# First layer norm and value projection of a two-layer transformer: two phases, or one program

## Chip, core, metric

One core of a Trainium2 chip runs the whole kernel. The metric is the device time of one execution in microseconds (us). The kernel before was run three times: median 1577.65 us (1577.35 to 1579.54).

## What is computed

x is 2 x 1024 x 256 in f32. The reference adds four blocks to x in turn; each takes a layer norm of x first:

```
x = x + cross_attention_0(ctx_1024, layernorm(x), mask, g1, b1, g2, b2, Wq, Wkv, Wout)
x = x + experts(layernorm(x), ...)
x = x + cross_attention_1(layernorm(x), ctx_1024, ctx_1024, mask, ...)
x = x + quantised_ffn(layernorm(x), ...)
```

In the first block the keys and values come from both a context of 77 rows per batch element and the normed x (1024 rows). Of it this document needs the norm, twice over with a gain and a bias, and the values:

```
ln_lat = layer_norm(latents, g2, b2)          # latents = layernorm(x)
xn     = layer_norm(ctx, g1, b1)
kv     = concatenate([xn, ln_lat], axis=1) @ Wkv   # 256 -> 2 x 1024
k, v   = split(kv, 2, axis=-1)
```

## The kernel before

x is held as 16 tiles of 128 rows by 256, transposed it is two k-tiles of 128 features by 2048 columns. Products are made from two parts: a high part of every operand (type fp32r) and a low part, the difference; high x high, high x low and low x high are added up in PSUM. A `Block` holds one program for each engine, ordered by semaphores; between blocks all engines meet at a barrier, and semaphores are cleared (L45).

**norm_phase** (n1, L66) is the first block. SyncE's queue (SP) loads x in four groups of four tiles, the identity, the norm's parameters, the context, then the value weights (`wv_raw`) and the columns of Wq and Wk (`ctx_wraw`, two transfers each). VectorE takes statistics (L154, L158), and normalises (L170) group by group, with the statistics of the next group ahead of the normalising of this one; behind the first group come the context's statistics and the zeroing of ct (L186), behind the second the context's normalising. TensorE turns two tiles at a time into one of four PSUM banks (`ptr`, L256: four transposes a bank, eight banks in all; the context's at L263). ScalarE takes the root of the variance (L204), and empties each bank twice with gain and bias (L217): into yt in f32, into the high part yh; behind bank 3 it makes ct (L239). POOL makes the low part yl = yt - yh of each bank (L141). VectorE splits the context last (L191, L193).

**value_phase** (L275) is the second block. VectorE splits the value weights (cast L327, difference L329). ScalarE copies the two parts of a tile of yh and yl into small operands `zs` (L355, L356), which TensorE uses as stationary operands: 12 matmuls of 512 columns a tile (two halves of 1024 columns, two k-tiles, three products, L390), for 16 tiles of x and two of context. VectorE copies one half out of PSUM (L337, L345), ScalarE the other (L366, L377), into one of two buffers `vs`; SP stores it to `v_scratch` in HBM (L302, L307), and the same buffer is copied to again when the store has landed. These are loops of two tiles an iteration. POOL meanwhile splits the columns of Wq and Wk (L318, L320), which the attention takes from the start (L605).

The attention block follows (L438), then experts, the second attention, a norm by the same norm_phase (n4, with statistics ready), and the quantised feed-forward. The change touches n4 only in the form of the function.

Of the kernel before, what the change touches and what calls it, by code (L numbers as in the profile page):

```python
# [16 lines left out]
ds = bass.ds  # L17

P = 128
B = 2  # L20
# [45 lines left out]
def norm_phase(nc, tag, x, ident, yt, yh, yl, prefetch, load=None, twice=None, stats=None):  # L66
# [4 lines left out]

    with ExitStack() as stack:
        al = Alloc(nc, stack, tag)
# [3 lines left out]
        taken = stats is not None  # L80
        stats = stats if taken else al.sb("stats", [P, SLOTS, 6])
# [3 lines left out]
        ptr = [al.ps(f"ptr{i}", [P, KT, 2 * P]) for i in range(4)]  # L85
        eps_set = al.sem("eps_set")
        stats_done = al.sem("stats_done")
# [4 lines left out]
        ident_in = al.sem("ident_in")  # L92
        x_in = [al.sem(f"x_in{g}") for g in range(4)]
# [3 lines left out]
        par_in = al.sem("par_in")  # L97
# [5 lines left out]
        if twice:  # L103
            ctx_dram, ctx_h, ctx_l, par_dram = twice
            c_in = al.sb("c_in", [P, B, D])
            cn = al.sb("cn", [P, B, D])
            par = al.sb("par", [P, 4, KT])
            ct = al.sb("ct", [P, KT, B, CP])
            pct = al.ps("pct", [P, KT, B, CP])
# [3 lines left out]
        BANKS = NT // 2  # L113

        @block.sync
        def _(sp):
            if load:
                x_dram, ident_dram = load
                for g in range(GROUPS):
                    tiles = slice(g * GT % (NT // B), g * GT % (NT // B) + GT)  # L120
                    sp.dma_start(x[:, g * GT:(g + 1) * GT, :],
                                 x_dram[g * GT // (NT // B)].rearrange("(t p) d -> p t d", p=P)[:, tiles, :]
                                 ).then_inc(x_in[g], 16)
                    if g == 0:
                        sp.dma_start(ident[:, :], ident_dram).then_inc(ident_in, 16)
            if twice:
                sp.dma_start(par[:, :, :], par_dram).then_inc(par_in, 16)
                sp.dma_start(c_in[0:C, :, :], ctx_dram.rearrange("b s d -> s b d")).then_inc(par_in, 16)
            for dst, src, sem in prefetch:
                sp.dma_start(dst, src).then_inc(sem, 16)  # L130
            if twice:
                sp.wait_ge(par_in, 32)

        if yh is not None:
            @block.gpsimd
            def _(pool):

                for bank in range(BANKS):
                    pool.wait_ge(yh_done, bank + 1)
                    cols = slice(bank * 2 * P, (bank + 1) * 2 * P)  # L140
                    nc.gpsimd.tensor_tensor(yl[:, :, cols], yt[:, :, cols], f32(yh[:, :, cols]), ALU.subtract)  # L141

        @block.vector
        def _(dve):
# [4 lines left out]
            def moments(src, rows, slot, first, count):  # L149

                nonlocal tiles
                if not taken:
                    for t in range(count):
                        nc.vector.bn_stats(stats[0:rows, slot + t, :], src[0:rows, first + t, :]).then_inc(stats_done, 1)  # L154
                    tiles += count
                    dve.wait_ge(stats_done, tiles)
# [17 lines left out]
            if load:  # L174
                dve.wait_ge(x_in[0], 16)
            moments(x, P, 0, 0, GT)
            for g in range(GROUPS):
                if g + 1 < GROUPS:
                    if load:
                        dve.wait_ge(x_in[g + 1], 16)  # L180
                    moments(x, P, (g + 1) * GT, (g + 1) * GT, GT)
                normalise(y, x, P, g * GT, g * GT, GT, z_done)
                if twice and g == 0:
                    dve.wait_ge(par_in, 32)
                    moments(c_in, C, CONTEXT, 0, B)
                    nc.vector.memset(ct[:, :, :, :], 0.0).then_inc(cpad, 1)  # L186
                if twice and g == 1:
                    normalise(cn, c_in, C, CONTEXT, 0, B, c_ready)
            if twice:
                dve.wait_ge(ct_done, KT)  # L190
                nc.vector.tensor_copy(ctx_h[:, :, :, :], ct[:, :, :, :]).then_inc(ctx_split, 1)  # L191
                dve.wait_ge(ctx_split, 1)
                nc.vector.tensor_tensor(ctx_l[:, :, :, :], ct[:, :, :, :], f32(ctx_h[:, :, :, :]), ALU.subtract)  # L193

        @block.scalar
        def _(act):
            rounds = 0

            def root(rows, slot, count):
# [3 lines left out]
                second = twice and slot < CONTEXT  # L203
# [4 lines left out]
            def leave(bank):  # L208

                act.wait_ge(turned, bank + 1)  # L210
                cols = slice(bank * 2 * P, (bank + 1) * 2 * P)
                for dst in (yt, yh):
                    if dst is None:
                        continue
                    if twice:
                        for k in range(KT):
                            last = nc.scalar.activation(dst[:, k, cols], ptr[bank % 4][:, k, :], ACT.Identity,  # L217
                                                        bias=par[:, 3, k:k + 1], scale=par[:, 2, k:k + 1])
                    else:
                        last = nc.scalar.activation(dst[:, :, cols], ptr[bank % 4][:, :, :], ACT.Copy)  # L220
                    last.then_inc(yt_done if dst is yt else yh_done, 1)
# [4 lines left out]
            if twice:  # L226
                act.wait_ge(par_in, 32)
                root(C, CONTEXT, B)
            for g in range(GROUPS):
                if g + 2 < GROUPS:  # L230
                    root(P, (g + 2) * GT, GT)
                leave(2 * g)
                leave(2 * g + 1)
                if twice and g == 1:

                    act.wait_ge(cturned, 1)
                    act.wait_ge(cpad, 1)
                    for k in range(KT):
                        nc.scalar.activation(ct[:, k, :, 0:C], pct[:, k, :, 0:C], ACT.Identity,  # L239
                                             bias=par[:, 1, k:k + 1], scale=par[:, 0, k:k + 1]).then_inc(ct_done, 1)  # L240

        @block.tensor
        def _(pe):
            if load:
                pe.wait_ge(ident_in, 16)
            for g in range(BANKS):

                pe.wait_ge(z_done, 2 * g + 2)
                if g >= 4:

                    pe.wait_ge(yt_done, g - 3)
                    if yh is not None:
                        pe.wait_ge(yh_done, g - 3)
                for i in range(2):
                    for k in range(KT):
                        last = pe.transpose(ptr[g % 4][:, k, i * P:(i + 1) * P],  # L256
# [8 lines left out]

H0, DH = 16, 64  # L270
INNER = H0 * DH
# [2053 lines left out]
```

## Time and profile before

| | |
|---|---|
| median of three runs | 1577.65 us |
| the profiled execution | 1580.72 us |
| its span | 1578.9 us |
| PE busy | 1337.8 us (85%) |
| DVE busy | 978.9 us (62%) |
| ACT busy | 688.1 us (44%) |
| POOL busy | 705.8 us (45%) |
| DMA | 38.31 MB, mean 24 GB/s |

The profile records one execution. PE is TensorE's matmuls, PEld its weight loads, DVE is VectorE, ACT is ScalarE, POOL is GpSimd, SP the queue of SyncE; PEq is the sequencer of TensorE. Matmuls overlap, so the start-to-start distance tells their rate, and not the duration of one. A row of the timeline gives start, duration (for xN of all N together), engine, line, operation, output and inputs, and in brackets the idle time before it with what ended it. A granted clock of 1.00 is 2.4 GHz on TensorE, 0.50 is 1.2 GHz; over a stretch it is a mean. 1 per cent of the span is 15.8 us; the two phases that change take the first 92 us.

### The profile page before, as it was taken

The numbers are of one execution on the slowest core, as the hardware profiler recorded it, in microseconds if no ns is written. First come the engines' busy times: TensorE is split into PE (matmuls) and PEld (weight loads), VectorE is DVE, ScalarE is ACT, GpSimd is POOL, SyncE is SP. The second block draws the span as 40 slices with busy tenths as digits, with TensorE's granted clock in tenths as the row PEclk, the third lists the DMA queues.
The fourth block names the chain that finished last, engine by engine and source line by source line (L and its number), as shares of the span: only waits on it lengthen the run. The fifth ranks groups of instructions, "written<-read, shape, count | busy, mean of one in ns | idle before, by whom it ended". The sixth has DMA issues, their size and how long they took to land. (4 is left out here: it accounts for less than half of the span.)

```text
span 1578.9 us, 24751 instructions
## 1 busy us (share of the span) xinstructions
PE 1337.8 (85%) x8338; PEld 830.5 (53%) x8349; DVE 978.9 (62%) x1751; ACT 688.1 (44%) x930; POOL 705.8 (45%) x323
## 2 busy tenths in 40 slices
PE   2969999999999999999999999979996676689008
PEld 2845555555555555555555555547665554468008
DVE  5255566565565566656556656563886689466884
ACT  4414434444343444443444434345553433347653
POOL 3205766757667577576676666632001332100100
PEclk9979999999999999999999999989997778889559
DMA  4430000000000000000000000032003000000001
GB/s 145 173 112 1 15 1 14 14 14 0 14 14 0 14 14 0 14 14 5 9 14 14 0 14 0 0 106 74 1 1 93 1 1 1 1 0 0 0 0 54
DMA packets 38111, 38.31 MB, mean 24 GB/s; under 512 B 2606, under 2 KB 34714, under 8 KB 38068
## 3 DMA queue, kind: packets, MB, share of 16 engines
q1 hardware_dynamic: 38068, 37.75, 7.3%
q8 instruction: 25, 0.41, 0.1%
q14 instruction: 18, 0.15, 0.0%
HBM read 26.49 MB, written 11.12 MB: 24 GB/s over the span
## 5 line engine op out<-in xcount | busy, mean ns | idle before, releaser
L590 POOL TENSOR_TENSOR att_acc<-att_acc,att_probs 128x1024 f32<-128x1024 f32 (+1 forms) x224 | 531.3, 2372 | 85.2 <-ACT att_probs L638 44.8
L694 DVE TENSOR_REDUCE att_mx<-att_side 128x1 f32<-128x512 f32 x528 | 339.2, 686 | 84.5 <-PE att_side L784 83.4
L638 ACT ACTIVATE att_probs<-att_sc 128x1024 f32<-128x1024 f32 x256 | 261.7, 1025 | 224.7 <-PE att_sc L825 215.7
L833 PE MATMUL att_po<-att_probs,att_v 128*64 128x512 f32 (+1 forms) x1152 | 268.4, 601 | 0.0
L585 POOL TENSOR_TENSOR att_acc<-att_probs 128x1024 f32<-128x1024 f32 x32 | 76.6, 2393 | 242.0 <-ACT att_probs L638 242.0
L833 PEld LDWEIGHTS att_po<-att_probs,att_v 128*64 128x64 f32 (+1 forms) x1152 | 74.2, 136 | 143.2 <-issue 133.3
L720 DVE SCALAR_TENSOR_TENSOR res_x<-att_side,att_o_inv,res_x 128x256 f32<-128x256 f32 x264 | 115.6, 479 | 35.7 <-PE att_side L813 25.4
L825 PE MATMUL att_sc<-att_qh,att_kh 64*128 64x512 f32 (+1 forms) x576 | 126.5, 434 | 5.1 <-ACT att_probs L638 3.3
L784 PE MATMUL att_side<-att_kh,att_qh 64*128 64x512 f32 x528 | 122.8, 461 | 6.5 <-DVE att_mx L694 5.4
L825 PE MATMUL att_sc<-att_qh,att_kl 64*128 64x512 f32 (+1 forms) x576 | 115.5, 396 | 0.0
L825 PE MATMUL att_sc<-att_qm,att_onesr 64*128 64x512 f32 (+1 forms) x576 | 114.6, 392 | 0.0
L825 PE MATMUL att_sc<-att_ql,att_kh 64*128 64x512 f32 (+1 forms) x576 | 114.4, 392 | 0.0
L2229 PE MATMUL ffn_pm<-ffn_wt_h,res_yh 128*128 128x256 f32 x96 | 28.5, 296 | 74.1 <-DVE res_yl L2176 74.1
L640 ACT ACTIVATE att_probs<-att_sc,att_mcol 77x1024 f32<-77x1024 f32 x32 | 35.5, 1109 | 112.9 <-PE att_sc L825 112.9
L813 PE MATMUL att_side<-att_wop,att_o_raw 64*128 64x256 f32 x528 | 79.9, 397 | 5.4 <-DVE res_x L720 3.8
L825 PEld LDWEIGHTS att_sc<-att_qh,att_kh 64*128 64x128 f32 (+1 forms) x576 | 53.3, 180 | 53.5 <-issue 44.5
L784 PEld LDWEIGHTS att_side<-att_kh,att_qh 64*128 64x128 f32 x528 | 50.3, 186 | 57.8 <-DVE att_mx L694 51.8
L1532 POOL TENSOR_TENSOR nar_pr<-nar_pr,nar_tot 128x1232 f32<-128x1232 f32 x16 | 36.0, 2247 | 88.3 <-DVE nar_tot L1693 88.3
L1966 POOL PARTITION_ALL_REDUCE ffn_scale<-ffn_peak x5 | 2.2, 435 | 161.9 <-DVE ffn_peak L2096 130.0
L780 PE MATMUL att_side<-res_yh,att_wh 128*128 128x512 f32 x136 | 62.1, 457 | 14.2 <-ACT att_wl L605 10.4
L1130 ACT ACTIVATE moe_hidden<-moe_pup 128x512 bf16<-128x512 f32 (+1 forms) x96 | 50.0, 594 | 46.9 <-PE moe_pup L1367 46.9
L714 DVE RECIPROCAL att_o_inv<-att_side 128x8 f32<-128x8 f32 x33 | 6.9, 208 | 101.3 <-PE att_side L807 101.3
(308 smaller groups left out, 2447.7 us busy)
## 6 DMA issues: line engine op xcount, KB each, us to landing
v_scratch<-val_vs SPq DMA_DIRECT2D x16, 512.0 KB
att_v<-v_scratch SPq DMA_DIRECT2D x16, 512.0 KB
moe_raw<-w_upT SPq DMA_DIRECT2D x2, 1408.0 KB
res_x<-x SPq DMA_DIRECT2D x4, 512.0 KB, 6.4
moe_raw<-w_downT SPq DMA_DIRECT2D x2, 1024.0 KB, 7.5
out<-res_x SPq DMA_DIRECT2D x4, 512.0 KB, 2.9
att_qm<-att_maxrow SPq DMA_DIRECT2D x66, 2.0 KB
wv_raw<-L_xattn_Wkv SPq DMA_DIRECT2D x1, 1024.0 KB
```

Of the source, the lines that this page charges most:

```text
L585: nc.gpsimd.tensor_tensor(a[:, :, :], probs[(j * NKT) % PSLOTS][:, :, :], slot[:, :, :], ALU.add).then_inc(acc_done, 2)
L590: nc.gpsimd.tensor_tensor(a[0:rows, :, :], a[0:rows, :, :], slot[0:rows, :, :], ALU.add).then_inc(acc_done, 1)
L638: nc.scalar.activation(dst, src, ACT.Exp).then_inc(exp_done, 1)
L694: nc.vector.tensor_reduce(mx[:, 4 * head + tile, half:half + 1], bank[:, :], AX.X, ALU.max).then_inc(side_done, 1)
L720: last = nc.vector.scalar_tensor_tensor(out=x[:, tile + at, :], in0=bank[:, at * D:(at + 1) * D], scalar=o_inv[:, 4 * head + local + at:4 ...
L780: last = pe.matmul(bank[:, 0:w], wt[:, k, s, :], rhs, start=(m == 0), stop=(m == 5))
L784: last = pe.matmul(bank[:, :], qh[unit % 2][rows, tile * P:(tile + 1) * P], kh[kslot][rows, half * TB:(half + 1) * TB], start=True, stop=True)
L813: last = pe.matmul(bank[:, tile * D:(tile + 1) * D], o_raw[rows, local * P:(local + 1) * P], wop[rows, :], start=(tile == 0), stop=True, s ...
L825: last = pe.matmul(dst[0:rows, h, :], kk[rows_of[h], cols], qq[rows_of[h], :], start=(m == 0), stop=(m == 3))
L833: last = pe.matmul(po[rows_of[h], :], v[j // 2][0:rows, t, rows_of[h]], pr[0:rows, h, :], start=(t == 0), stop=(t == NKT - 1), skip_group_ ...
L1130: nc.scalar.activation(hidden[n % 2][0:HR[i], i, :], pup[i][0:HR[i], :], ACT.Relu).then_inc(relu_done, 1)
L1532: nc.gpsimd.tensor_tensor(p, p, tot[n % 2][:, :].unsqueeze(2).to_broadcast([P, H1, C]), ALU.mult).then_inc(norm_done, 1)
```

## The change

norm_phase (for n1) and value_phase become one function, norm_and_values_phase, with one block. norm_phase stays for n4, without its options.

- The barrier between them goes, the operands `zs` with their copies too: TensorE takes columns of yh and yl themselves. A tile's values wait for the high and low part of its own bank.
- VectorE splits the value weights after the normalising of groups 0, 1 and the context, ahead of the statistics of groups 2 and 3 (which now both stand ahead of the normalising of group 2). The copies of values stand behind all of it and the context's split.
- TensorE: turns 0 to 3, the context's, values 0 and 1, turns 4 and 5, values 2 and 3, turns 6 and 7, then values 4 to 17. Three banks `ptr` in place of four (and PSUM is full).
- ScalarE: the roots of groups 2 and 3 behind banks 0 to 3 and ct; its copies of values in between.
- POOL splits Wq and Wk behind all eight low parts.
- All loops are written out.

```diff
@@ VectorE
+            dve.wait_ge(x_in[0], 16)
             moments(x, P, 0, 0, GT)
+            dve.wait_ge(x_in[1], 16)
+            moments(x, P, GT, GT, GT)
+            normalise(y, x, P, 0, 0, GT, z_done)
+            dve.wait_ge(par_in, 32)
+            moments(c_in, C, CONTEXT, 0, B)
+            nc.vector.memset(ct[:, :, :, :], 0.0).then_inc(cpad, 1)
+            normalise(y, x, P, GT, GT, GT, z_done)
+            normalise(cn, c_in, C, CONTEXT, 0, B, c_ready)
+            dve.wait_ge(w_in, 16)
+            nc.vector.tensor_copy(wh[:, :, :], raw[:, :, :]).then_inc(w_split, 1)
+            dve.wait_ge(w_split, 1)
+            nc.vector.tensor_tensor(wl[:, :, :], raw[:, :, :], f32(wh[:, :, :]), ALU.subtract).then_inc(w_split, 1)
+            for g in range(2, GROUPS):
+                dve.wait_ge(x_in[g], 16)
+                moments(x, P, g * GT, g * GT, GT)
+            for g in range(2, GROUPS):
                 normalise(y, x, P, g * GT, g * GT, GT, z_done)
+            dve.wait_ge(ct_done, KT)
+            nc.vector.tensor_copy(ctx_h[:, :, :, :], ct[:, :, :, :]).then_inc(ctx_split, 1)
+            dve.wait_ge(ctx_split, 1)
+            nc.vector.tensor_tensor(ctx_l[:, :, :, :], ct[:, :, :, :], f32(ctx_h[:, :, :, :]),
+                                    ALU.subtract).then_inc(ctx_split, 1)
+            for n in range(TILES):
+                leave(n)
@@ a copy of values out of PSUM (VectorE's; ScalarE's move(n) likewise for the other half)
+            def leave(n):
+                rows = rows_of_tile(n)
+                dve.wait_ge(mm_done, n + 1)
+                if n >= 2:
+                    dve.wait_ge(stored[n % 2], n // 2 * 16)
+                nc.vector.tensor_copy(vs[n % 2][0:rows, 0:TB], pv[n % 2][0][0:rows, :]).then_inc(v_dve, 1)
@@ ScalarE
             root(P, 0, GT)
             root(P, GT, GT)
+            act.wait_ge(par_in, 32)
+            root(C, CONTEXT, B)
+            leave(0)
+            leave(1)
+            leave(2)
+            leave(3)
+            act.wait_ge(cturned, 1)
+            act.wait_ge(cpad, 1)
...
+            root(P, 2 * GT, GT)
+            root(P, 3 * GT, GT)
+            move(0)
+            move(1)
+            leave(4)
+            leave(5)
+            move(2)
+            move(3)
+            leave(6)
+            leave(7)
+            for n in range(4, TILES):
+                move(n)
@@ POOL
+            for bank in range(BANKS):
+                pool.wait_ge(yt_done, bank + 1)
+                pool.wait_ge(yh_done, bank + 1)
+                cols = slice(bank * 2 * P, (bank + 1) * 2 * P)
+                nc.gpsimd.tensor_tensor(yl[:, :, cols], yt[:, :, cols], f32(yh[:, :, cols]),
+                                        ALU.subtract).then_inc(yl_done, 1)
+            pool.wait_ge(wqk_in, 16 * 4)
...
@@ TensorE
+            def values(n):
+                rows = rows_of_tile(n)
+                if n < NT:
+                    pe.wait_ge(yh_done, n // 2 + 1)
+                    pe.wait_ge(yl_done, n // 2 + 1)
+                    high, low = (z[:, :, n * P:(n + 1) * P] for z in (yh, yl))
+                else:
+                    pe.wait_ge(ctx_split, 2)
+                    high, low = (z[:, :, n - NT, 0:C] for z in (ctx_h, ctx_l))
+                if n >= 2:
+                    pe.wait_ge(v_act, n - 1)
+                    pe.wait_ge(v_dve, n - 1)
...
+            for bank in range(4):
+                turn(bank)
+            pe.wait_ge(c_ready, B)
...
+            pe.wait_ge(w_split, 2)
+            values(0)
+            values(1)
+            turn(4)
+            turn(5)
+            values(2)
+            values(3)
+            turn(6)
+            turn(7)
+            for n in range(4, TILES):
+                values(n)
```

## Rows read from the trace of the kernel before

**Rows 1.** Waits, 28 to 93 us: total, times, longest (us).
```profile
PE val_pv L390 <- DVE val_wl L329: 11.4, 1, 11.4
```

**Rows 2.** Stretches: length, busy time of each engine (instructions), granted clock, DMA, GB/s.
```profile
36.87:87.75 50.88, 50.84 (x216) 40.54 (x216) 11.76 (x18) 18.72 (x46) 14.25 (x4) 1.00 0.42 170
87.75:92.33 4.58, 0.00 (x0) 0.00 (x0) 0.68 (x1) 0.59 (x1) 0.00 (x0) 0.89 0.24 80
92.33:120.60 28.27, 16.40 (x55) 10.44 (x55) 18.35 (x41) 5.06 (x10) 2.20 (x5) 0.66 0.28 78
```

**Rows 3.** Timeline from the last low part to the first value matmul.
```profile
30.74 1.26 POOL L141 TENSOR_TENSOR res_yl<-yt,res_yh 128x512 fp32r<-128x512 f32 x1 [0.56 <-ACT res_yh L217]
...
32.96 1.23 DVE L327 CAST val_wh<-wv_raw 128x2048 fp32r<-128x2048 f32 x1 [7.96 <-PEq L45]
...
34.22 2.29 DVE L329 TENSOR_TENSOR val_wl<-wv_raw,val_wh 128x2048 fp32r<-128x2048 f32 x1
...
36.87 0.77 PE L390 MATMUL val_pv<-val_wh,val_zs 128*128 128x512 f32 x1 [11.45 <-DVE val_wl L329]
```

**Rows 4.** Timeline of PE: early value matmuls (one or two a row), the last.
```profile
37.43 0.63 PE L390 MATMUL val_pv<-val_wl,val_zs 128*128 128x512 f32 x1
37.86 1.05 PE L390 MATMUL val_pv<-val_wh,val_zs 128*128 128x512 f32 x2
...
40.29 0.63 PE L390 MATMUL val_pv<-val_wh,val_zs 128*128 128x512 f32 x2
...
87.32 0.39 PE L390 MATMUL val_pv<-val_wh,ctx_l 128*77 128x512 f32 x1
```

**Rows 5.** Timeline of DVE in the norm, 12 to 18 us.
```profile
12.86 1.34 DVE L154 BATCH_NORM_STATS2 n_stats<-res_x 128x6 f32<-128x256 f32 x4
...
14.53 0.15 DVE L167 RECIPROCAL n_rstd<-n_rstd 128x4 f32<-128x4 f32 x1
14.71 1.38 DVE L170 TENSOR_SCALAR n_y<-res_x,n_mv,n_rstd 128x256 f32<-128x256 f32 x4
...
16.20 0.73 DVE L170 TENSOR_SCALAR n_cn<-n_c_in,n_mv,n_rstd 77x256 f32<-77x256 f32 x2
16.85 1.40 DVE L154 BATCH_NORM_STATS2 n_stats<-res_x 128x6 f32<-128x256 f32 x4
```

**Rows 6.** DMA: issue of the Wq columns on SP, and size and time to landing.
```profile
5.39 1.43 SPq L130 DMA_DIRECT2D ctx_wraw<-L_xattn_Wq  x2
```
```profile
ctx_wraw<-L_xattn_Wq SPq DMA_DIRECT2D x1, 1024.0 KB, 10.7
```

**Rows 7.** Timeline of ACT in the norm.
```profile
12.71 0.30 ACT L204 ACTIVATE n_rstd<-n_mv,n_eps 77x2 f32<-77x2 f32 x1 [3.47 <-DVE n_mv L158]
...
14.85 1.00 ACT L217 ACTIVATE yt<-n_ptr,n_par 128x256 f32<-128x256 f32 x2
...
15.75 1.02 ACT L217 ACTIVATE res_yh<-n_ptr,n_par 128x256 fp32r<-128x256 f32 x2
```

**Rows 8.** Timeline of DVE and POOL side by side, at 17 to 20 and at 1216 us.
```profile
16.85 1.27 POOL L141 TENSOR_TENSOR res_yl<-yt,res_yh 128x512 fp32r<-128x512 f32 x1 [16.42 <-ACT res_yh L217]
...
18.66 1.26 POOL L141 TENSOR_TENSOR res_yl<-yt,res_yh 128x512 fp32r<-128x512 f32 x1 [0.54 <-ACT res_yh L217]
18.76 1.32 DVE L170 TENSOR_SCALAR n_y<-res_x,n_mv,n_rstd 128x256 f32<-128x256 f32 x1
...
1215.64 0.74 DVE L1651 TENSOR_TENSOR nar_vb<-nar_vt,nin_head 128x616 f32<-128x616 f32 x1
...
1216.30 1.89 DVE L1651 TENSOR_TENSOR nar_vb<-nar_vt,nin_head 128x616 f32<-128x616 f32 x1
```

**Rows 9.** Timeline of PE in the experts' phase: transposes among matmuls.
```profile
1058.25 1.04 PE L1276 MATMUL moe_pw<-res_ident,moe_y 128*128 128x128 f32 x8
1059.04 0.47 PE L1290 MATMUL moe_pout<-res_yh,moe_gate_h 128*8 128x512 f32 x1
```

**Rows 10.** Groups of instructions, 25 to 90 us: busy, mean ns, idle before.
```profile
L337 DVE COPY val_vs<-val_pv 128x512 f32<-128x512 f32 x16 | 11.1, 692 | 35.4 <-PE val_pv L390 35.4
```

More of the change, by code:

```diff
@@ new lines, in _ @@
+        @block.tensor
+        def _(pe):
+            for bank in range(BANKS):
+                pe.wait_ge(z_done, 2 * bank + 2)
+                if bank >= 4:
+                    pe.wait_ge(yt_done, bank - 3)
+                for i in range(2):
+                    for k in range(KT):
+                        last = pe.transpose(ptr[bank % 4][:, k, i * P:(i + 1) * P],
+                                            y[:, 2 * bank + i, k * P:(k + 1) * P], ident[:, :])
+                last.then_inc(turned, 1)
@@ L113, in norm_phase, with rows_of_tile @@
         BANKS = NT // 2
+        TILES = NT + B
+        def rows_of_tile(n):
+            return P if n < NT else C
         @block.sync
         def _(sp):
[L117 to L125, printed above, removed]
@@ L151, in moments @@
                 nonlocal tiles
[L152 to L156, printed above, removed]
+                for t in range(count):
+                    nc.vector.bn_stats(stats[0:rows, slot + t, :], src[0:rows, first + t, :]).then_inc(stats_done, 1)
+                tiles += count
+                dve.wait_ge(stats_done, tiles)
                 for t in range(slot, slot + count):
@@ L202, in root @@
                 act.wait_ge(var_done, rounds)
-                second = twice and slot < CONTEXT
+                second = slot < CONTEXT
                 nc.scalar.activation(rstd[0:rows, slot:slot + count], mv[0:rows, slot:slot + count, 1], ACT.Sqrt,
@@ new lines, in values @@
+            def values(n):
+                rows = rows_of_tile(n)
+                if n < NT:
[5 more added lines that the diff above has]
+                    high, low = (z[:, :, n - NT, 0:C] for z in (ctx_h, ctx_l))
+                if n >= 2:
+                    pe.wait_ge(v_act, n - 1)
+                    pe.wait_ge(v_dve, n - 1)
+                parts = [(z, w, k) for k in range(KT) for z, w in ((high, wh), (high, wl), (low, wh))]
+                for half in range(2):
+                    cols = slice(half * TB, (half + 1) * TB)
@@ L389, in tile @@
                     for m, (z, w, k) in enumerate(parts):
-                        last = pe.matmul(pv[i][n][0:rows, :], z(k), w[:, k, cols],
+                        last = pe.matmul(pv[n % 2][half][0:rows, :], z[:, k, :], w[:, k, cols],
                                          start=(m == 0), stop=(m == len(parts) - 1))
                 last.then_inc(mm_done, 1)
-            with pe.Fori(0, NT // 2) as g:
-                for i in range(2):
-                    pe.wait_ge(z_ready, g * 2 + i + 1)
-                    pe.wait_ge(v_act, g * 2 + (i + 1))
-                    pe.wait_ge(v_dve, g * 2 + (i + 1))
-                    tile(i, P, lambda k: zs[i][:, 0, k, :], lambda k: zs[i][:, 1, k, :])
```

318 lines of the change are left out of this document (129 added, 189 removed).

## The prediction

> **What bounds the kernel now.** I read the waits first. Between the end of the first norm and the attention the longest wait of TensorE is 11.4 us, ended by the low weight part of L329 [rows 1]. The stretches give the frame: the value matmuls fill 36.87 to 87.75 us with PE busy 50.84 of 50.88 us; then come 4.58 us of last copies, last store and barrier, then the attention's own start [rows 2]. The timeline shows what stands ahead of the values: the last low part on POOL (30.74 + 1.26 = 32.00), a phase barrier (0.96), the weight cast (1.23), the weight difference (2.29, end 36.51), and the first matmul at 36.87, 0.36 later [rows 3]. All four steps are serial. So the reader is to see a stage that TensorE bounds with no slack, behind a stage in which it mostly waits. Everything after 87.7 us starts when the values end, and nothing there hangs on an absolute time; what the values' end gains, the kernel gains.
>
> TensorE starts its values slowly: the spacing of matmuls is 0.43 us (37.43 to 37.86) and 3.42 us go by over the first eight (36.87 to 40.29); the other 207 spacings to the last one (87.32) take 47.03 us, 0.227 each [rows 3, 4]. So one tile of 12 costs 2.73 us at the full rate, the slow start 3.42 - 8 x 0.227 = 1.60 us, and the last matmul ends at 87.71.
>
> **The change, part by part.** I rebuild the new timeline on each engine, up to the first value matmul, then from there to the last.
>
> *VectorE up to the weights.* Up to the zeroing of ct it is as before. The statistics of group 2 (12.86 to 14.53) are no longer ahead of group 1's normalising, so that chain moves up by 1.65 us: the context's tiles start at 14.55 instead of 16.20 and end near 15.28; VectorE is at the weight cast at 15.2 [rows 5]. The weights must have landed. The value weights are issued at 4.72, ahead of the Wq columns, which are issued at 5.39 and land 10.7 us later, at 16.1; all on SP's queue [rows 6]. By the bytes ahead of them I put the value weights at 13 to 14.5 us: no wait. Bounds: 0 and 0.9 us (if they only came with Wq).
>
> *ScalarE.* After the root of the context (12.71 + 0.30) it no longer waits for group 2 but empties bank 0 at once: the yt pass starts at 13.0 instead of 14.85, a pass of two takes 0.90, so yh of bank 0 is there at 14.9, and a bank costs 1.8 us; bank 3 ends at 20.3; ct and the roots of groups 2 and 3 follow, the last near 24.9, in time for VectorE below [rows 7].
>
> *POOL against VectorE.* This is the unknown term. The low parts on POOL (1.26 each) before ran beside statistics, which they don't slow (four take 1.34 alone at 12.86, 1.40 beside a low part at 16.85) [rows 5, 8]. Now they meet the weight cast and the weight difference. Rows bound it: a normalising instruction of 0.40 (1.38 for four) takes 1.32 when a low part began just ahead of it; of a tensor_tensor with both inputs in SBUF one takes 0.74 where it came first, and the next 1.89, POOL in between [rows 5, 8]. So they exclude each other, one instruction at a time in turn. Low part 0 becomes ready at 15.0, during the context's normalising, and goes first: 15.2 to 16.45. Cast 16.45 to 17.7; low part 1 to 18.9; difference 18.9 to 21.15. First value matmul 0.36 later, at 21.5. Ends: 19.1 with no exclusion (15.2 + 1.23 + 2.29 + 0.36), 22.8 if POOL also takes its third turn. I take 21.5, since the rows show turns.
>
> The Trainium skill (SBUF — State Buffer, Who interferes with whom) says that whichever of the two issues first holds the shared ports for the whole instruction. By that rule, were the cast first by some tenths, the order would be cast, low part 0, difference, and the first matmul at 20.4; the trace agrees with the rule as far as the 1.32 and 1.89 go.
>
> *First value tiles.* The transposes of banks 2, 3 and the context leave TensorE idle from about 16 us, so I charge the slow start again, 1.60 us. Tile 0: 21.5 to 25.85; tile 1 to 28.55.
>
> A sentence on that toll: the Trainium skill (TensorE: Matmul & The Clock Gate, Part 1) reports 6, 11 or 14 slow matmuls for one kernel from run to run; by that, as an estimate, the toll would be 1.2 to 2.8 us. The trace shows eight, and I stay with them.
>
> *Turns 4 to 7, now between value tiles.* Between fast matmuls eight transposes take 0.79 us (1058.25 to 1059.04), and the rate stays high after them [rows 9]. Two such pairs of banks with their waits: 1.7 us added to the path. Needed: normalised tiles of group 2. VectorE: statistics of groups 2 and 3, 1.75 each, to 24.7, normalising 1.5 each (0.15 and 1.38), to 26.2 and 27.7. In time for 28.55.
>
> *The new wait.* VectorE's first copy of values (0.69) now stands behind all that and the context split (0.8): 28.6 to 29.3. TensorE, done with turn 5 at 29.4, needs exactly that buffer for tile 2: a tie, cost 0.0 to 0.1. This is what is late next; each microsecond by which VectorE is late is one of the kernel. Stores: the first is issued at 29.5; before, one had landed inside the 4.2 us between issue and reuse (PE never waited [rows 2]), so the buffer of tile 2 is free by 33.7 and its copy done by 34.4; tile 4 needs it at 35.7. Hidden. ScalarE empties banks 4 and 5 (3.6 us) to 32.9, ahead of copies 2 and 3 (done 35.5, needed by 38.5) and banks 6, 7 to 39.1, ahead of copy 4. Hidden by 1.5 us or more.
>
> *The rest.* From 29.45: 16 tiles x 2.73 = 43.6, turns 6 and 7 0.85, the last one's tail 0.15: the values end at 74.05 instead of 87.71, 13.7 us earlier. As a sum: 36.87 - 21.5 = 15.4 earlier start, less 1.7 for turns that were in the norm. Costed at nothing: the stationary copies that go (ScalarE is busy 18.7 of 50.9 us there, and TensorE never waits [rows 2]); the loops written out (no gap between tiles now to win); the split of Wq and Wk on POOL (14.25 us of work), which starts near 40.5 and ends at 55, used first near 79; beside it the value copies keep 692 ns in the mean, as before [rows 10]; SP's queue, as all loads leave before the first store. The last norm of the kernel does the same work with one constant less: nothing. The 4.58 us of the end and the 28.27 us of the attention's start stay [rows 2].
>
> Sum: the profiled execution took 1580.72 us (span 1578.9), which is 3.1 above the median of the runs. 1580.72 - 13.7 = 1567.0; from the median 1577.65 - 13.7 = **1564.0**. A measurement of this kernel tells about 0.2%, 3.2 us, from no change.
>
> **Rivals.**
> - *No exclusion on the two weight instructions.* Start at 19.1, VectorE ready with its first copy at 27.0, and that bounds TensorE: values end 71.6, gain 16: 1561.6. For it: nothing in the rows; against: the 1.89 [rows 8]. 11%.
> - *VectorE becomes the bound at the head.* POOL goes first also before the difference, or weights land late: first matmul near 22.8, VectorE's copy at 30.7 to 31.5, TensorE waits 1 to 2 us: gain 11 to 12.3, 1565.4 to 1566.6. For it: low part 2 is ready at 18.6, as low part 1 ends. Against: turns in the rows. 17%.
> - *The attention takes some back.* Its start runs at a mean granted clock of 0.66 [rows 2], so some matmuls there are at the lower of two levels; which ones depends on the time at which they fall. Another pattern gives 1 to 3 us either way: 1561 to 1567. 14%.
> - *The head is no overlap* (a wait that I overlooked holds tile 0 to the end of the norm, near 30): gain under 5: 1573 and more. Against: the waits of tile 0 name bank 0 and the weights alone. 2%.
> - *Slower: the value stretch loses the high clock.* Place: the two turns and the wait ahead of tile 2. If TensorE stayed at half rate, 216 matmuls would cost 0.20 more each, 43 us, 1.6 of it paid already: 1564.0 + 41.6 = 1605.6. It decides from 69 slow matmuls (13.7 / 0.20) on. Against: transposes among matmuls at 1058 us left the next ones fast [rows 9], and no gap above 1 us is foreseen. 2%.
>
> **Numbers.** Forecast 54%. Range: the ends of the contention term (1561.6 and 1565.3), the attention's 1 to 3 us and the wait of the second rival give 1560.5 to 1568.0; the last two rivals lie outside. Faster by over 0.2%: 0.95; same 0.03; slower 0.02.
>
> **What would show it.** The first value matmul at 21.5 (19 to 23), the weight cast ahead of 18 us and stretched or pushed by POOL; the difference ending at 21; 216 value matmuls with a last one near 73.7; transposes in two packets of eight in 0.8 us; TensorE waiting under 1 us at tile 2, if at all, and then for VectorE's copy; 4.6 us from the last matmul to the attention. Wrong would be: a wait of TensorE over 2 us inside the values, matmuls at 0.43 us spacing beyond the first dozen, or an attention that is longer than before by over 3 us.

## The result, and the profile after

| | before | after |
|---|---|---|
| runs | 4 | 4 |
| median | 1577.50 us | 1561.38 us |
| lowest to highest | 1575.21 to 1579.54 | 1556.24 to 1561.95 |
| profiled execution | 1580.72 us | 1561.22 us |
| its span | 1578.9 us | 1559.4 us |

The ratio is 0.9890 with an interval of 0.9866 to 0.9915. Applied to 1577.65 us that is 1560.3 us (1556.5 to 1564.2): faster, as forecast, 3.7 us below the forecast of 1564.0 and 0.2 below the low end of its range. Two later comparisons of the same two kernels gave 0.9916 and 0.9889 (below), so the three ratios put the gain at 13.3 to 17.5 us, and how much of it comes from the changed stage is read from the traces. (Ratios leave out runs that are over 1.5% above the fastest of their kernel; that touches one kernel below, the one with the attention starting at 78.3 us.)

The change can act only ahead of the attention. The attention's first transfer is issued by SP at 79.26 us, in place of 92.34: 13.08 us earlier.

```profile
79.26 0.36 SPq L541 DMA_DIRECT2D att_keep_u<-ctx_mask  x1
```

The stretches of after that answer to [rows 2] (same columns):

```profile
20.35:74.50 54.15, 54.14 (x232) 42.41 (x232) 18.50 (x45) 19.13 (x39) 23.28 (x11) 1.00 0.40 161
74.50:79.30 4.80, 0.00 (x0) 0.00 (x0) 0.69 (x1) 0.59 (x1) 0.05 (x1) 0.92 0.23 76
79.30:107.50 28.20, 16.58 (x55) 10.50 (x55) 18.32 (x41) 4.85 (x10) 2.15 (x5) 0.65 0.28 78
```

TensorE is still without slack (54.14 of 54.15 us; 216 matmuls and 16 transposes). The end (4.80) and the attention's start (busy times, and a clock of 0.65 against 0.66) are those of [rows 2]. Ahead of the values, the wait of 11.4 us [rows 1] is 3.1; the view of waits, 15 to 95 us (total, times, longest):

```profile
DVE val_vs L281 <- PE val_pv L400: 35.5, 16, 3.0
...
PE val_pv L400 <- DVE val_wl L296: 3.1, 1, 3.1
```

The timeline of VectorE in the norm, which answers to the weight rows of [rows 3] and to [rows 5]:

```profile
15.15 0.73 DVE L271 TENSOR_SCALAR val_cn<-val_c_in,val_mv,val_rstd 77x256 f32<-77x256 f32 x2
15.80 1.22 DVE L294 CAST val_wh<-wv_raw 128x2048 fp32r<-128x2048 f32 x1
17.05 3.24 DVE L296 TENSOR_TENSOR val_wl<-wv_raw,val_wh 128x2048 fp32r<-128x2048 f32 x1
...
25.33 1.38 DVE L271 TENSOR_SCALAR val_y<-res_x,val_mv,val_rstd 128x256 f32<-128x256 f32 x4
...
26.98 0.48 DVE L305 TENSOR_TENSOR ctx_l<-val_ct,ctx_h 128x312 fp32r<-128x312 f32 x1
27.38 1.28 DVE L281 COPY val_vs<-val_pv 128x512 f32<-128x512 f32 x2
```

and of POOL beside it:

```profile
15.62 8.31 POOL L235 TENSOR_TENSOR res_yl<-yt,res_yh 128x512 fp32r<-128x512 f32 x4 [15.18 <-ACT res_yh L329]
```

The cast runs unstretched, the difference takes 3.24 in place of 2.29 [rows 3], and POOL's four low parts form one row of 8.31 us in place of 4 x 1.26 = 5.04: a blocked instruction is recorded with its wait (one alone is shown below, 2.52 us). TensorE, from the first value matmul:

```profile
20.35 0.80 PE L400 MATMUL val_pv<-val_wh,res_yh 128*128 128x512 f32 x1 [3.15 <-DVE val_wl L296]
20.95 0.63 PE L400 MATMUL val_pv<-val_wl,res_yh 128*128 128x512 f32 x1
...
23.93 0.40 PE L400 MATMUL val_pv<-val_wh,res_yl 128*128 128x512 f32 x1
...
27.44 0.39 PE L400 MATMUL val_pv<-val_wh,res_yl 128*128 128x512 f32 x1
27.68 1.03 PE L379 MATMUL val_ptr<-res_ident,val_y 128*128 128x128 f32 x8
28.46 0.48 PE L400 MATMUL val_pv<-val_wh,res_yh 128*128 128x512 f32 x1
...
74.09 0.40 PE L400 MATMUL val_pv<-val_wh,ctx_l 128*77 128x512 f32 x1
```

The first value matmul is 36.87 - 20.35 = 16.52 us earlier. It follows the end of the weight difference (17.05 + 3.24 = 20.29) by 0.06 us, where before it was 0.36 [rows 3]. First to last take 53.74 us in place of 50.45 [rows 3, 4], 3.29 more: the first eight spacings 3.58 in place of 3.42 (0.16); two gaps of 1.02 around eight transposes, each 0.79 above a normal spacing (1.58); and the other 205 spacings (74.09 - 23.93 - 2 x 1.02) / 205 = 0.2347 in place of 0.2272, together 1.54. Of these, 0.17 are the matmul behind each turn, which is followed after 0.32 (28.46 to 28.78); the others follow each other after 0.234, which makes 1.37. The end gives 0.15 more: 16.52 - 3.29 - 0.15 = 13.08. No gap shows at tile 2 (28.46 follows the transposes that start at 27.68 by 0.78). The profile gives the first eight matmuls, 0.43 us apart, the same granted clock of 1.00 as those behind them, so that the cause of their spacing isn't read from it:

```profile
20.35:23.90 3.55, 3.55 (x8) 2.81 (x9) 3.44 (x18) 1.72 (x6) 3.55 (x3) 1.00 0.01 2
```

The two profiled executions differ by 19.5 us, not 13.1. Behind the attention's first transfer the same program runs; the executions of identical kernels (next section) show that its time scatters.

### The profile page after: what moved, and what is told of

Same layout as the page of the kernel before. It is cut to its first block and busy times, and to the rows that moved or that the text cites. A ratio compares the mean times of both kernels' runs of the same rounds, so it can differ in the third digit from the quotient of the medians.

```text
span 1559.4 us, 24540 instructions
## 1 busy us (share of the span) xinstructions
PE 1329.7 (85%) x8338; PEld 822.5 (53%) x8349; DVE 976.3 (63%) x1750; ACT 677.7 (43%) x898; POOL 709.2 (45%) x323
## 5 line engine op out<-in xcount | busy, mean ns | idle before, releaser
L797 PE MATMUL att_side<-res_yh,att_wh 128*128 128x512 f32 x136 | 62.2, 457 | 14.5 <-ACT att_wl L622 8.4
```

What stands on the lines that cost most here:

```text
L797: last = pe.matmul(bank[:, 0:w], wt[:, k, s, :], rhs, start=(m == 0), stop=(m == 5))
```

## Experiments

"Start of the attention" is SP's first transfer of it in the profile; it reads the changed stage to some tenths, where the time of the whole scatters by several us. "First value matmul" is TensorE's.

**Both kernels again.**

> The kernel before, once more, as a control for all that lies behind the values. The first attention job on SyncE's queue started at 92.34 us before and at 79.26 after, 13.1 us earlier, but the two profiled executions differ by 19.5 us and the medians by 16.1. Theory (scatter of the rest): the 3 to 6 us beyond 13.1 are what the rest of the kernel varies by from one execution to the next; then this profile shows the same 92.3 us at that point, and a span that is several us off 1578.9. Rival (the rest gained, by where in time its work falls): the span is within 1 us of 1578.9 again. Ratio 1.000.

> The changed kernel, once more. Theory (scatter): attention starts at 79.3 us again, while the span is off 1559.4 by some us, and the ratio over more runs comes to (1577.65 - 13.1) / 1577.65 = 0.9917, 1564.5 us. Rival (the rest gained 3 us or more): span within 1 us of 1559.4 and a ratio of 0.9895 or less, 1561 us.

> The kernel before, a third profile, as a control of the scatter behind the values. Theory (scatter): first attention row at 92.3 us, span off the other two by some us. Rival: span within 1 us of theirs.

> The changed kernel a third time. Theory (the stage gives 13.1 us and the rest only scatters): attention's first job on SyncE's queue at 79 to 80 us, ratio 0.9915 to 0.9925. Rival (more than the stage is gained, as the first comparison's 0.989 has it): 0.990 or less. If a pair of heads in the attention is longer than the usual 113.8 us, the instruction queue shows 9 more packets for each such pair.

| kernel | first value matmul | slow matmuls | start of the attention | span |
|---|---|---|---|---|
| before, three profiles | 36.87, 38.4, 37.8 | 8, 14, 8 | 92.3, 95.2, 93.3 | 1578.9, 1576.1, 1576.3 |
| after, three profiles | 20.35, 19.96, 20.43 | 8, 13, 13 | 79.3, 79.8, 80.3 | 1559.4, 1560.7, 1557.8 |

Means of the start: 93.6 and 79.8, a gain of **13.8 us**. Timed: after 1563.58 against 1574.99 for 29 runs of the kernel before on the same chip, ratio 0.9916 (0.9889 to 0.9943), and 1561.24 against 1578.52 on another, 0.9889 (0.9871 to 0.9908). The copy of the kernel before against itself gave 0.9997 (0.9977 to 1.0017), with runs from 1569.5 to 1579.9. The first two intervals hold 13.8; the third, 14.5 to 20.3 us of 1577.65, lies just above it. So the timed gain may be some 3 us more than the stage's; what the traces say of the rest of the kernel is told under the range, below.

**Stationary operands without copies, in the old two-phase kernel.**

The copies into `zs` and their waits go, and TensorE's loop is written out:

```diff
-            with pe.Fori(0, NT // 2) as g:
-                for i in range(2):
-                    pe.wait_ge(z_ready, g * 2 + i + 1)
...
-                    tile(i, P, lambda k: zs[i][:, 0, k, :], lambda k: zs[i][:, 1, k, :])
+            for n in range(NT):
+                i = n % 2
...
+                tile(i, P, lambda k: yh[:, k, n * P:(n + 1) * P], lambda k: yl[:, k, n * P:(n + 1) * P])
```

> The kernel before with one part of the change alone: no stationary copies, TensorE's value loop written out, two phases and barrier as before. Theory: ScalarE had slack (18.7 of 50.9 us busy), so nothing: first value matmul at 36.9, attention at 92.3 (within 0.3), ratio 1.000. Rival (the copies or the loops held TensorE back at some tile, or reading the large tensors as stationary operand is slower): the value matmuls take over 0.5 us more or less than the 50.45 us from first to last start.

1577.40 us, ratio 1.0007 (0.9991 to 1.0023): no gain, start of the attention 94.3. From the first to the last value matmul it takes 51.83 us in place of 50.45, the rival's case: the spacing of the value matmuls is that of after, not of before. The next two take the edit's halves apart: the loop written out with the copies kept,

```diff
-            with pe.Fori(0, NT // 2) as g:
+            for g in range(NT // 2):
```

> The kernel before with TensorE's loop over the value tiles written out, and nothing else: the stationary copies stay. In the kernel before a value matmul follows the last one after 0.227 us, in the change and in e1_no_copies (no copies, and the loop written out) after 0.234 us, 1.4 us over all tiles. Theory A (the written-out code): 0.234 here too. Theory B (the operands: columns of the large tensors in place of the small copies): 0.227 here.

and the loop kept with the large tensors as operands. It takes the columns of tiles 0 and 1 for all 16 tiles, so the values of tiles 2 to 15 are left out:

```diff
-                    tile(i, P, lambda k: zs[i][:, 0, k, :], lambda k: zs[i][:, 1, k, :])
+                    tile(i, P, lambda k: yh[:, k, i * P:(i + 1) * P], lambda k: yl[:, k, i * P:(i + 1) * P])
```

> [...] Theory A (the written-out code costs the 3%): 0.227 us a matmul. Theory B (the large tensors as stationary operands): 0.234.

Value matmuls of TensorE that fall in 45 to 65 us (length, busy time, count, granted clock, DMA share, GB/s), for before, after, the copies gone, the loop written out alone, and the large operands alone:

```profile
45.00:65.00 20.00, 20.00 (x90) 1.00 0.45 184
```
```profile
45.00:65.00 20.00, 20.00 (x87) 1.00 0.45 185
```
```profile
45.00:65.00 20.00, 20.00 (x87) 1.00 0.47 191
```
```profile
45.00:65.00 20.00, 20.00 (x90) 1.00 0.49 200
```
```profile
45.00:65.00 20.00, 20.00 (x87) 1.00 0.47 194
```

90 matmuls with the small operands, looped or written out; 87 with columns of the large tensors, looped or written out. The granted clock is 1.00 in all five, and the DMA share doesn't sort them (0.45 in one with 90 matmuls and in one with 87, and the most traffic in one with 90). So it is the operand's place: behind the slow start a matmul follows after 0.227 us with the small operands, after 0.233 with the large ones in these two kernels, and after 0.234 in the change. Whether its layout (128 columns out of rows of 2048 elements) or something else of the large tensors does it was not separated.

Writing out the loop has an effect of its own, at the first matmul. VectorE's difference and TensorE's first value matmul, with the loop written out alone:

```profile
35.04 2.29 DVE L329 TENSOR_TENSOR val_wl<-wv_raw,val_wh 128x2048 fp32r<-128x2048 f32 x1
```
```profile
37.38 0.79 PE L390 MATMUL val_pv<-val_wh,val_zs 128*128 128x512 f32 x1 [11.14 <-DVE val_wl L329]
```

It starts 0.05 us behind the difference. In the four profiles with the loop the gap is 0.35 to 0.39, in the written-out ones, wherever TensorE waits for the difference, 0.05 to 0.06. Why the loop takes 0.3 us here no run shows.

**The weights split late, as in the old order, all else as changed.**

```diff
             normalise(cn, c_in, C, CONTEXT, 0, B, c_ready)
-            dve.wait_ge(w_in, 16)
-            nc.vector.tensor_copy(wh[:, :, :], raw[:, :, :]).then_inc(w_split, 1)
...
             for g in range(2, GROUPS):
                 normalise(y, x, P, g * GT, g * GT, GT, z_done)
+            dve.wait_ge(w_in, 16)
+            nc.vector.tensor_copy(wh[:, :, :], raw[:, :, :]).then_inc(w_split, 1)
...
             dve.wait_ge(ct_done, KT)
```

> The changed kernel with one part undone: the value weights are split behind the normalising of all groups, all else as in the change. Theory (the head is bound by VectorE's order): statistics and normalising of groups 2 and 3 take 6.4 us ahead of the cast, which then starts near 22.3 and, with POOL's low parts done, is followed by the difference to 25.8; first value matmul at 26.2 instead of 20.35, attention 5.8 us later than in the change, at 85.1. VectorE's first copy is no bound. Rival (the early start was only slack): attention at 80 or earlier.

1570.46 us, ratio 0.9964 (0.9943 to 0.9984); start of the attention 87.9, 2.8 later than expected (the first value matmul 28.48, expected 26.2). VectorE's timeline shows what the expectation missed:

```profile
18.94 0.38 DVE L259 BATCH_NORM_AGGREGATE val_mv<-val_stats 128x2 f32<-128x6 f32 x4
21.86 0.18 DVE L268 RECIPROCAL val_rstd<-val_rstd 128x4 f32<-128x4 f32 x1 [2.54 <-ACT val_rstd L319]
...
24.88 1.22 DVE L299 CAST val_wh<-wv_raw 128x2048 fp32r<-128x2048 f32 x1
26.13 2.29 DVE L301 TENSOR_TENSOR val_wl<-wv_raw,val_wh 128x2048 fp32r<-128x2048 f32 x1
```

VectorE waits 2.54 us for ScalarE's root of group 2, which stands behind four banks and ct. In the change the weight split fills this wait, so 4.4 us of work cost its successors less than 2: group 3 is normalised by 26.7 in the change and by 25.0 in this kernel. The early split is worth 87.9 - 79.8 = 8.1 us.

**POOL held off after its first low part.**

```diff
             for bank in range(BANKS):
+                if bank == 1:
+                    pool.wait_ge(w_split, 2)
```

> The changed kernel, with POOL's low part of bank 1 held until the value weights are split, so that only low part 0 can stand in their way. Theory (VectorE and POOL exclude each other on the difference): it takes 2.29 instead of 3.24 us, the first value matmul is at 19.4 instead of 20.35, VectorE's first copy near 26.4, and attention starts 0.95 us earlier, near 78.3. Rival (the 3.24 has another cause, as the landing of the Wk columns): the difference stays above 3.0 us and attention stays at 79.3. Rival 2 (VectorE's copy is the bound behind it): difference short, attention at 79.3 all the same.

First value matmul 20.25, start of the attention 79.1. VectorE and POOL:

```profile
15.70 1.22 DVE L296 CAST val_wh<-wv_raw 128x2048 fp32r<-128x2048 f32 x1
16.95 3.24 DVE L298 TENSOR_TENSOR val_wl<-wv_raw,val_wh 128x2048 fp32r<-128x2048 f32 x1
```
```profile
15.52 2.52 POOL L237 TENSOR_TENSOR res_yl<-yt,res_yh 128x512 fp32r<-128x512 f32 x1 [15.09 <-ACT res_yh L331]
20.27 3.76 POOL L237 TENSOR_TENSOR res_yl<-yt,res_yh 128x512 fp32r<-128x512 f32 x3 [2.23 <-DVE val_wl L298]
```

Low parts 1 to 3 come only behind the difference, which still takes 3.24. So my account, low part 1 between cast and difference, fell. What delays the difference by 0.95 is low part **0**: its record begins at 15.52 and lasts 2.52 in place of 1.26, to 18.04, so it stood behind the cast (to 16.92) and held up the difference (from 16.95). The time, 1567.42 us, ratio 0.9942 (0.9919 to 0.9966), is some 3 to 6 us more than the start of the attention accounts for, with runs from 1559.3 to 1576.7; see the loop, below.

**All transposes ahead of the values: the mixing alone taken back** (ScalarE's copies of values behind all its banks likewise).

```diff
+            for bank in range(4, BANKS):
+                turn(bank)
             pe.wait_ge(w_split, 2)
-            values(0)
-            values(1)
-            turn(4)
...
-            for n in range(4, TILES):
+            for n in range(TILES):
                 values(n)
```

> The changed kernel with one part undone: all eight banks are turned and emptied ahead of the first value tile (TensorE and ScalarE), weights still split early, one block, no copies. Theory: turn 7 needs bank 4 emptied, which ScalarE does by 28; first value matmul near 28.4 us; the values then take 50.8 us (slow start paid) and end near 79.2, against 74.5 in the change: attention at 84.0, 4.7 us later than in the change. So of the 13.1 us the mixing gives 4.7, the weights inside the norm and the missing barrier the other 8.4. Rival (the mixing gives nearly all): attention at 90 or later; or (nothing, the barrier gave it): 80 or earlier.

1569.72 us, ratio 0.9946 (0.9929 to 0.9964). First value matmul 29.16, start of the attention 85.1: mixing is worth 5.3 us. TensorE waited for group 2 and then for banks:

```profile
25.19 2.82 PE L373 MATMUL val_ptr<-res_ident,val_y 128*128 128x128 f32 x12 [7.41 <-DVE val_y L271]
28.42 1.09 PE L373 MATMUL val_ptr<-res_ident,val_y 128*128 128x128 f32 x4 [0.41 <-ACT res_yh L329]
29.16 0.78 PE L394 MATMUL val_pv<-val_wh,res_yh 128*128 128x512 f32 x1
```

Against the first profile of after the values start 8.8 us later and their last matmul 5.8 us later: they get 1.7 back as no transposes stand between them and 1.2 as only two matmuls, right behind the last transposes, are slow (six fewer by 0.20).

**TensorE kept busy ahead of the values**, by 14 transposes without use while it waits for the weights:

```diff
+            for m in range(14):
+                pe.transpose(pv[1][1][:, m % 4 * P:(m % 4 + 1) * P], ident[:, :], ident[:, :])
             pe.wait_ge(w_split, 2)
```

> The changed kernel with 14 transposes of the identity into the last value bank, ahead of the wait for the weights, where TensorE idles from 17.2 to 20.35 us; they are extra work, and the bank is overwritten. Theory (the slow start of the values comes from TensorE having done little before): with TensorE busy from 14.5 us on, the clock rises before the values or early in them, the first eight spacings shrink from 3.6 to between 1.9 and 2.6 us, and attention starts 1.0 to 1.7 us earlier, if VectorE's first copy (27.4 to 28.1) does not take it: then TensorE waits up to 1.3 us ahead of tile 2. Rival (the rate depends on time alone): the first eight spacings stay at 3.5 us and attention is at 79.3 or later.

The slow start went (the ninth value matmul follows the first by 1.97 us, not 3.58), and TensorE ran into the next bound:

```profile
17.28 3.12 PE L412 MATMUL val_pv<-res_ident 128*128 128x128 f32 x14
20.64 0.50 PE L400 MATMUL val_pv<-val_wh,res_yh 128*128 128x512 f32 x1 [0.23 <-DVE val_wl L296]
...
22.61 0.40 PE L400 MATMUL val_pv<-val_wh,res_yl 128*128 128x512 f32 x1
...
28.50 0.47 PE L400 MATMUL val_pv<-val_wh,res_yh 128*128 128x512 f32 x1 [1.09 <-DVE val_vs L281]
```

It waits 1.09 us at tile 2 for VectorE's first copy, the wait that the prediction, with a slow start ahead of it, put at 0.0 to 0.1. Start of the attention 79.3. Yet the whole took **1587.19 us**, ratio 1.0056 (1.0030 to 1.0082). The next version also moves VectorE's first copy ahead of the context's split:

```diff
+            leave(0)
             dve.wait_ge(ct_done, KT)
...
-            for n in range(TILES):
+            for n in range(1, TILES):
                 leave(n)
```

> e4_warm, and VectorE's copy of value tile 0 ahead of the split of the context. Theory (what e4_warm won on the slow start, 1.6 us, it lost at tile 2 to a wait of 1.1 us for that copy): VectorE's first copy ends near 27.6, the wait falls to 0.3 us, attention starts at 78.3 to 78.6. Rival (another wait takes its place): 79.3 as before. For the whole time the attention's loop decides: code position of TensorE as in e4_warm, so 1575 us or more by that theory; 1562 if the slow passes of e4_warm were chance.

The wait at tile 2 fell to 0.34 and the attention starts at 78.3, the earliest of all versions. Six runs: 1557.1, 1562.6, 1562.8, 1575.8, 1584.3, 1585.8; ratio 0.9910 (0.9875 to 0.9945), without the last two. With six transposes in place of 14:

> The same with 6 transposes instead of 14 (16 instructions fewer on TensorE). Theory (what TensorE has done in the microseconds before sets its rate): less of the slow start goes, attention at 79.0 to 79.8. Rival (six are as good as fourteen): first eight value spacings 2.0 us. By code position the attention's loop may have another share of long passes than with 14: if none, the time is 1562 to 1564 us.

14 slow matmuls, so these six didn't help; no wait at tile 2, start of the attention 80.9, 1561.78 us, 0.9904 (0.9876 to 0.9931), as after. And with the 14 transposes behind the values, where they change nothing ahead:

> The changed kernel with the 14 transposes of e4_warm put behind the last value tile instead of ahead of the first: the same number of instructions on TensorE ahead of the attention's loop, but no warming of the values. e4_warm was 24 us slower than the change, and its profile had three of eight passes of the attention's loop at 119 to 121 us instead of 113.8, each with 9 more packets in the instruction queue. Theory (code position: where the loop of TensorE lies in its instruction memory decides whether a pass has to fetch it again): passes of 118 us or more again, 1575 us or more. Rival (the warming, by the time at which things fall): all passes at 113.8, about 1564 + 3.

1566.05 us, 0.9933 (0.9907 to 0.9960); start of the attention 80.2. All its passes of the attention's loop took 113.8 us, so the theory of this run, that the number of instructions ahead brings the long passes, fell. No version was clearly better than the change.

## Why the prediction was right or wrong

Two terms of the sum were wrong: POOL's share ahead of the values, put at 2.4 us and measured at 0.95, and the copies and loops that go, costed at nothing and measured at 1.37 us lost and 0.3 won. With a weight cast 0.6 later than forecast they nearly cancel. What put the time outside the range was a third step, that the kernel gains what the values' end gains, with 1 to 3 us for the attention's start and nothing for the some 1450 us behind it.

- **POOL against VectorE: wrong in order and size.** The prediction let low part 0 go first and put low part 1 between the weight instructions: 6.3 us from the cast's start (15.2) to the first value matmul (21.5), 2.4 of them POOL's. Measured: cast first, low part 0 behind it, then the difference, and 4.54 or 4.55 us in each of three profiles (15.80 to 20.35, 15.42 to 19.96, 15.88 to 20.43). POOL's share is 3.24 - 2.29 = 0.95, so 1.5 less than forecast; 0.3 more goes with the written-out loop (0.06 in place of 0.36 behind the difference). Against it, VectorE came to the cast 0.2 to 0.7 later than forecast; in the first profile 0.6, as the context's statistics waited for their transfer until 12.23, in place of 11.58. There that is -1.5 - 0.3 + 0.6: 20.35 in place of 21.5. That VectorE and POOL exclude each other held; who was first did not. The prediction's other order, with the cast ahead, gave 20.4, but from a cast at 15.2; that it fits to 0.05 is luck. The rule behind it, of the Trainium skill (SBUF — State Buffer, Who interferes with whom), is that the one that issues first holds the ports for its whole instruction. The trace agrees that each ran whole (cast 1.22, as alone); it doesn't show that the first to issue won, as POOL's record begins at 15.62 and the cast's at 15.80. Why POOL lost to the cast and won against the difference at 17.05 no run here separates.
- **Removed copies and loops costed at nothing: wrong by size.** No wait hid there, as forecast, but the matmuls themselves slowed from 0.227 to 0.234 us, 1.37 us in all. The three kernels on the operands show it, and that writing out the loop has no part in that; it has in the 0.3 us above.
- **Slow start: right in kind, loose in size.** Eight slow matmuls forecast; 8, 13 and 13 measured in three executions, a toll of 1.6 to 2.6 us by 0.20 us each. The Trainium skill (TensorE: Matmul & The Clock Gate, Part 1) reports 6, 11 or 14 from run to run; the trace agrees that the count changes from one execution to the next, and before has 8, 14 and 8.
- **Turns between values: right.** 1.75 us measured for two packets (two times 0.79, and 0.09 at the matmul behind each), 1.7 forecast, the matmuls after that at full rate.
- **Tile 2: a near tie, as forecast.** VectorE's first copy starts at 27.38 and takes 0.7, TensorE comes at 28.46: some 0.4 us to spare, with the slow start of eight. That this is what is late next is shown by the kernel without a slow start, which waits 1.09 there.
- **The end, the attention's start, the split of Wq and Wk: right**, all within 0.3 us of [rows 2] or hidden.
- **Sum.** The start's 1.15 won and the spacing's 1.37 lost nearly cancel: the last matmul ends at 74.49, forecast 74.05. The stage gave 13.1, 15.4 and 13.0 us in the three pairs of profiles, 13.8 in the mean; forecast 13.7. This agreement is in part luck of two errors.
- **Range and what lies behind the stage: wrong.** From the last head output that the first attention takes out of PSUM (`att_o_raw`) to the end, before took 546.5, 541.4 and 543.1 us in its three profiles and after 536.8, 541.5 and 538.3. That looks like a gain of 5 us, but the other kernels deny it: the six profiles that run the code of before there took 538.8 to 546.5, mean 541.9, the ten that run the code of after 536.8 to 548.1, mean 541.6. So this part scatters by ten us, whichever code it is, and the range had 1 to 3 us for it. The first pair's 19.5 us are 13.1 from the stage, 9.7 from this scatter and -3.3 between the two (a long pass of 3.7, see the loop, below). One comparison of few runs carries an interval of 0.25% on either side (3.9 us). With it (its 3.9 and the range's 3.75, added as squares) the range had to be about 1558.6 to 1569.4. The 1560.3 by the first ratio lies inside that and just outside the stated one; by the other two ratios it is 1564.4, inside both, and 1560.1, outside the stated one. Why two of three timed gains (17.3 and 17.5) are over 3 us above the stage's 13.8 stays open.
- **Rivals.** "No exclusion" fell (3.24 against 2.29). "VectorE bounds the head" fell for this kernel; where the slow start is gone VectorE does bound TensorE, by 1.09 us at tile 2. "The attention takes some back" fell: 28.20 against 28.27 us in the first pair, and from its first transfer to its first `att_wop` 62.6 to 63.1 us in the three profiles of before, 62.6 to 63.2 in those of after. The slower rival fell: the clock held at 1.00.
- **The gain in parts**, from one profile each: the early weight split 8.1 us (taking it back delays the attention from 79.8 to 87.9), the mixing of transposes and values 5.3 (to 85.1). Together 13.4 of 13.8 (each measured with the other in place, so that they need not add up); neither works without the common block, which takes the barrier's 0.96 [rows 3] too. Both rest on one profile of the variant, where the start of one kernel scatters by 1.0 us (after) to 2.8 (before).

## What to carry to other kernels

Look for the longest wait of the engine that also has work for the next phase, and put that work there: the weight split cost its successors under 2 of its 4.4 us. Where POOL and VectorE meet on two-input or wide instructions, reckon both orders: each instruction of POOL that gets in ahead of the weights costs up to its 1.26 us here, and one got in where two were forecast. Compare a stage's gain by marks in several profiles, since the whole scatters by more, and price a removed copy with the rate of what read it. A range for the whole kernel needs the scatter of the part that doesn't change.

## What the runs showed that I had not expected

**A loop that fetches its code again.** Two kernels with 14 more transposes ahead of the values took up to 25 us more than after (1587.19 against some 1562), and none of it ahead of the attention. The first attention repeats a pass of 113.8 us eight times. In the profile of after, the start-to-start distance of the last two copies of `att_wop` is 117.5 (count, shortest, median and longest ns, first and last start):

```profile
L665 ACT ACTIVATE att_wop<-att_wo x2: 407/408/408, 825.2 to 942.7; 128x256 f32 x2
```

In the kernel with 14 transposes three passes took 119.6 to 120.8, in its successor four took 119.5 to 120.6. Each long pass goes with nine more packets of the instruction queue; the queue rows of the profile's page for the profile of after with a long pass, and the other one without:

```profile
q8 instruction: 36, 0.59, 0.2%
```
```profile
q8 instruction: 27, 0.44, 0.1%
```

That is 0.15 MB, 16 KB a packet; the kernels with two, three and four long passes have 45, 54 and 63. Where a long pass begins, TensorE waits for nothing that the profile knows ("issue"); waits of the kernel with 14 transposes, 330 to 345 us:

```profile
PE att_sc L844 <- issue: 3.9, 2, 2.5
```

and the stretch of 10 us there, with 35 matmuls, and the same one of an undisturbed profile of after, with 58:

```profile
330.00:340.00 10.00, 7.29 (x35) 3.82 (x35) 4.37 (x10) 2.90 (x4) 3.11 (x2) 0.88 0.24 62
340.00:350.00 10.00, 8.48 (x52) 6.80 (x50) 5.37 (x9) 4.70 (x5) 4.11 (x2) 0.78 0.01 2
```
```profile
330.00:340.00 10.00, 9.30 (x58) 5.58 (x60) 7.01 (x14) 4.98 (x6) 3.25 (x2) 1.00 0.19 57
```

The granted clock falls to 0.88 and 0.78 behind the wait. So a pass with fetches costs 3.7 to 7 us. The profiled execution of the kernel with 14 transposes is 25.3 us longer than the second one of after: its three long passes make 18.9 of them, and 6.6 lie behind the last `att_o_raw`, in the part that scatters. The Trainium skill (Runtime: NRT & Kernel Launch, Instruction fetch mechanics) says that instructions come in blocks of 16 KiB and that a taken branch to a block that isn't held stalls until it is fetched; the packet size and the wait at the head of a pass agree. Why some passes fetch and others of the same execution don't stays open. The number of instructions ahead of the loop doesn't decide it alone: the version with 14 transposes behind the values has as many and showed no long pass in its profile, while the kernel after had one in one profile of three, the one with all transposes first had two, and before none in three. The runs without a profile can't be read for it; the wide spreads (1557 to 1586 for one kernel) would fit, which is argued, not shown.

**Operands out of a large tensor** cost 3% of the matmul rate (0.227 to 0.233 or 0.234 us at 512 columns), at the same granted clock.

**Transposes do take the slow start away**: with 14 right ahead the first value matmuls came at 0.23 to 0.34 us; six, followed by a wait of 1.87 us, left 14 matmuls at 0.43 us.
